# A decoder block's cross-attention loop: value products in fours, the output turn as transposes, context laid out transposed

**Trace summary.** The page is one execution under the profiler, slowest core; times in us unless marked ns, Lnnn a source line. Parts: engine busy times, 40 slices in busy tenths (PEclk is TensorE's granted clock), DMA queues, the critical chain, the costliest instruction groups (busy, mean ns, idle before and its releaser), DMA issues.

```text
span 940.0 us, 16818 instructions
## 1 busy us (share of the span) xinstructions
PE 736.7 (78%) x5580; PEld 494.1 (53%) x5580; DVE 667.9 (71%) x1632; ACT 582.2 (62%) x774; POOL 470.1 (50%) x568
## 2 busy tenths in 40 slices
PE   3345678778778866589999999999993299999970
PEld 2134446545555534344545545454442299999970
DVE  4769999999999926677778787887725255555544
ACT  2426889889999981126674664755562267677740
POOL 2226796796795842131031533525237356566660
PEclk9755555556556556559999998999996599999995
DMA  9960000000000011333200100000004222222228
GB/s 299 336 193 0 1 1 1 1 1 1 1 1 1 1 45 25 106 112 108 68 7 18 47 7 29 16 10 25 4 21 135 58 61 77 76 73 80 78 60 226
DMA packets 66084, 56.63 MB, mean 60 GB/s; under 512 B 9712, under 2 KB 61296, under 8 KB 65872
## 3 DMA queue, kind: packets, MB, share of 16 engines
q1 hardware_dynamic: 56720, 43.04, 16.1%
q0 software_dynamic: 5056, 10.43, 3.3%
q10 hardware_dynamic: 4224, 2.10, 0.9%
HBM read 25.97 MB, written 29.57 MB: 59 GB/s over the span
## 4 chain that ended last, share of the span: by engine, by line
PE 47%; DVE 23%; issue 11%; POOL 9%; ACT 6%; DMA 4%; ACTq 1%; DVEq 0%; SPq 0%; POOLq 0%
PE slot L1207 5%; PE ops L1147 4%; PE slot L941 4%; DVE X_junk L1426 4%; DVE S_YZ L1356 4%; PE slot L1122 4%; DVE S_FB L1327 4%; PE bps L1220 3%; PE ops L1220 3%; POOL B_ROW L410 3%; PE tps L1108 3%; DVE S_YZ L1345 3%; PE slot L1130 2%; POOL rows L646 2%; PE ops L964 2%
## 5 line engine op out<-in xcount | busy, mean ns | idle before, releaser
L558 POOL TENSOR_TENSOR S_YZ<-S_YZ 128x512 f32<-128x512 f32 x128 | 189.6, 1515 | 64.3 <-ACT S_YZ L720 64.3
L1426 DVE CUSTOM_DVE_ANT_0 X_junk<-tps,X_MB 128x512 bf16<-128x512 f32 x256 | 166.7, 689 | 56.6 <-PE tps L1108 54.6
L806 ACT ACTIVATE X_W<-slot 128x1024 f32<-128x1024 f32 x128 | 130.8, 1024 | 106.7 <-PE slot L1130 106.6
L668 POOL DMA_INDIRECT picks<-F_ROUT,F_GOAL x94 | 101.6, 1080 | 75.8 <-DVE F_ROUT L1663 57.2
L941 PE MATMUL slot<-S_UQT,S_UKT 32*128 32x256 f32 x256 | 81.2, 477 | 62.0 <-DVE S_YZ L1345 60.5
L1108 PE MATMUL tps<-X_KFT,X_QFT 24*128 24x512 f32 x256 | 96.2, 545 | 9.4 <-DVE X_MX L1426 5.8
L1356 DVE SCALAR_TENSOR_TENSOR S_YZ<-S_YZ 128x1024 f32<-128x1024 f32 x64 | 103.1, 1632 | 0.0
L941 PEld LDWEIGHTS slot<-S_UQT,S_UKT 32*128 32x128 f32 x256 | 54.8, 299 | 89.3 <-DVE S_YZ L1345 70.3
L1327 DVE TENSOR_SCALAR S_FB<-slot 128x512 f32<-128x512 f32 x112 | 74.9, 684 | 17.5 <-PE slot L945 16.7
L945 PE MATMUL slot<-S_GQT,S_GKT 32*128 32x256 f32 x256 | 82.7, 442 | 0.0
L1122 PE MATMUL slot<-X_MBT,ident_bf 128*128 128x512 bf16 x256 | 80.5, 397 | 0.2 <-ACT X_W L806 0.2
(11 more groups left out here) (273 smaller groups left out, 1597.8 us busy)
## 6 DMA issues: line engine op xcount, KB each, us to landing
rows<-S_blank SPq DMA_DIRECT2D x17, 1040.0 KB, 12.3
F_RIN<-rows SPq DMA_DIRECT2D x47, 130.0 KB, 2.1
B_W<-w1T SPq DMA_DIRECT2D x16, 256.0 KB, 4.8
B_base<-w2T SPq DMA_DIRECT2D x16, 256.0 KB, 5.1
B_base<-ctx SPq DMA_DIRECT2D x8, 256.0 KB, 5.1
F_ZT<-picks SPq DMA_DIRECT2D x8, 256.0 KB, 8.5
F_ZT<-picks ACTq DMA_DIRECT2D x8, 256.0 KB, 9.0
picks<-F_ROUT,F_GOAL POOLq DMA_INDIRECT x94
```

Of the source, the lines that this page charges most:

```text
L558: g.tensor_tensor(Y[:, n % YR], Y[:, n % YR], Zr[:, n % ZR], ALU.add).then_inc(f_rdy, 1)
L806: act.activation(W[:, at:at + 2, 2 * j:2 * j + 2, :].rearrange("p h t n -> p h (t n)"), E_BANKS[k % 2][:, :, :], ACT.Exp, scale=SCALE).the ...
L1426: dve.tensor_tensor_reduce(out=junk[:, i, :], in0=tps[i][:, :], in1=MB[:, c % 2, t, :], scale=1.0, scalar=-3.0e38, op0=ALU.add, op1=ALU.ma ...
```

**Starting point.**

| what | value |
|---|---|
| time, median of 3 runs | 944.23 us (942.56 to 944.72) |
| the profiled execution: its time, its span | 941.7 us, 940.0 us |
| TensorE (PE) busy | 736.7 us, 78% of the span |
| VectorE (DVE) busy | 667.9 us, 71% |
| ScalarE (ACT) busy | 582.2 us, 62% |
| GpSimd (POOL) busy | 470.1 us, 50% |

**Reference program.**

```python
def softmax_attention(q, k, v, mask, Wq, bq, Wk, bk, Wv, bv, Wo, bo):     # 16 heads of 8
    qh = (q @ Wq.T + bq).reshape(B, S, H, D_K).transpose(0, 2, 1, 3)
    kh = (k @ Wk.T + bk).reshape(B, -1, H, D_K).transpose(0, 2, 1, 3)
    vh = (v @ Wv.T + bv).reshape(B, -1, H, D_K).transpose(0, 2, 1, 3)
    scores = jnp.where(mask, jnp.einsum('bhqd,bhkd->bhqk', qh, kh) / np.sqrt(D_K), -1e9)
    out = jnp.einsum('bhqk,bhkd->bhqd', softmax(scores, axis=-1), vh)
    return out.transpose(0, 2, 1, 3).reshape(B, S, D_MODEL) @ Wo.T + bo

x = x + hyperbolic_self_attention(layernorm(x))               # 8 batches of 256 x 128
x = x + softmax_attention(layernorm(x), ctx, ctx, mask, ...)  # ctx: 8 batches of 512 x 128
x = x + expert_layer(layernorm(x))   # 16 experts, the 4 best of -|x-key|^2 + x.rw + rb, weighted
```

**Patch.** The context comes from the host already transposed, so the items `ctx`, their copies by ScalarE and the tile `ctxT` go. The value products come 4 a half-step (`KEYS_AT`). The turn becomes two items, `turn0` and `turn1`, of four full transposes each instead of eight selecting matmuls; the logits become an item of their own, `lg`; each half-step holds one item, and `n3` moves from the last half-step to the third of the next batch. The copy of the values moves from VectorE to GpSimd, the mask of the keys (`mask_k`) from VectorE to ScalarE, and `choose` is split in two. GpSimd's sends of a batch are split in two groups of four, on either side of a batch's boundary.

```diff
-        CT = over_base(2 * TM * D).rearrange("p (k t d) -> p k t d", k=2, t=TM)
+        CT = over_base(2 * M).rearrange("p (k m) -> p k m", k=2)
...
-        T_FIRST = ((("ctx", 0), "m0"), (("kv0", 0), "m1"), (("kv1", 0), "m0"))
+        T_FIRST = ((("kv0", 0), "m1"), (("kv1", 0), "m0"))
         ROUND = ("e0", "e1", "e2", "e3", "t")
         T_NEXT = tuple((x, ROUND[i % 5]) for i, x in enumerate(
-            (("k0", 0), ("q0", 0), ("k1", 0), ("k2", 0), ("q1", 0), ("k3", 0), ("ctx", 1), ("kv0", 1), ("kv1", 1),
+            (("k0", 0), ("q0", 0), ("k1", 0), ("k2", 0), ("q1", 0), ("k3", 0), ("kv0", 1), ("kv1", 1),
              ("k0", 1), ("k1", 1), ("s0", 0), ("k2", 1), ("q0", 1), ("ks", 0))))
-        T_NEXT_AT = (-1, -1, -1, -1, -1, 0, 0, 1, 3, 6, 7, 9, 11, 13, 14)
-
-        T_LOOP = (("s1", 0, 0), ("k3", 1, 1), ("ctx", 2, 2), ("turn", -1, 3), ("kv0", 2, 4), ("q1", 1, 5),
-                  ("tr", -1, 6), ("kv1", 2, 7), ("proj", -1, 8), ("s0", 1, 10), ("k0", 2, 11), ("k1", 2, 12),
-                  ("q0", 2, 13), ("k2", 2, 14),
-                  ("n3", -1, 15))
-        T_TAIL = (("turn", B - 1), ("tr", B - 1), ("proj", B - 1), ("n3", B - 1), ("turn", B), ("tr", B))
-        ON_DVE = ("kv0", "kv1", "turn", "tr", "proj", "ks")
+        T_NEXT_AT = (-1, -1, -1, -1, -1, 0, 1, 3, 6, 7, 9, 11, 13, 14)
+
+        T_LOOP = (("s1", 0, 0), ("k3", 1, 1), ("n3", -2, 2), ("turn0", -1, 3), ("lg", -2, 4), ("q1", 1, 5),
+                  ("kv0", 2, 6), ("turn1", -1, 7), ("kv1", 2, 8), ("tr", -1, 9), ("s0", 1, 10), ("proj", -1, 11),
+                  ("k0", 2, 12), ("k1", 2, 13), ("q0", 2, 14), ("k2", 2, 15))
+        T_TAIL = (("turn0", B - 1), ("n3", B - 2), ("lg", B - 2), ("turn1", B - 1), ("tr", B - 1), ("proj", B - 1),
+                  ("n3", B - 1), ("lg", B - 1), ("tr", B))
+        ON_DVE = ("kv0", "kv1", "turn0", "turn1", "lg", "tr", "proj", "ks")
...
-                    sp.wait_ge(t_full, T_AT["ctx", c - 2] + 1)
-                    sp.dma_start(CT[:, p], ctx_t[c]).then_inc(c_in[p], 16)
+                    sp.wait_ge(t_full, T_AT["kv1", c - 2] + 1)
...
+            def values(c):
+
+                wait(g, pv_done, R * G * (c - 1))
+                g.wait_ge(*t_emptied("kv1", c))
+                g.tensor_copy(VX[:, c % 2, :, :, 0:8], heads(VST[:, :, :])).then_inc(vx_rdy, 1)
...
+            def send(c, tt):
+
+                p = c % 2
+                for j in range(TOPK):
+                    g.indirect_dma_start(out=rows[:, :], out_offset=bass.IndirectOffsetOnAxis(
+                        ap=IDX[:, p, tt, j:j + 1], axis=0), in_=ROW[:, p, tt, j, :], in_offset=None
+                        ).then_inc(sent[p], 16)
 
             for b in range(B):
                 if b + 1 < B:
                     q_features(b + 1, 1)
+                if b >= 3:
+                    send(b - 3, 1)
+                if b + 1 < B:
+                    values(b + 1)
                 if b + 2 < B:
                     k_features(b + 2)
                     q_features(b + 2, 0)
+                if b >= 2:
+                    send_ready(b - 2)
+                    send(b - 2, 0)
                 if b:
                     normal_rows(g, b - 1)
-                if b >= 2:
-                    send(b - 2)
-            send(B - 2)
-            send(B - 1)
+            send(B - 3, 1)
+            for c in (B - 2, B - 1):
+                send_ready(c)
+                send(c, 0)
+                send(c, 1)
 
...
             def out_copy_x(b, q):
                 act.wait_ge(pv_done, R * (b * G + 2 * q + 2))
-                if b and q == 0:
-                    act.wait_ge(t_full, T_AT["turn", b - 1] + 1)
+                if b:
+                    act.wait_ge(t_full, T_AT[("turn0", "turn1")[q], b - 1] + 1)
                 act.copy(OTX[:, q, :, :], ops[:, :, :]).then_inc(xo_rdy, 1)
+
+            def mask_k(c):
+
+                act.wait_ge(mt_in[c % 2], 16 * (c // 2 + 1))
+                if c >= 2:
+                    act.wait_ge(e_full, 2 * HS * (c - 1))
+                act.activation(MBT[:, c % 2], MT8[:, c % 2], ACT.Copy, bias=-BIG, scale=BIG).then_inc(mbt_rdy, 1)
...
                 for hs in range(HS):
                     weights_x(b, hs)
-                    if b and hs == 1:
+                    if b and hs == 3:
                         out_copy_x(b - 1, 1)
-                    if hs == 9:
+                    if hs == 11:
                         out_copy_x(b, 0)
-                    if b >= 2 and hs == 5:
+                    if b + 1 < B and hs == 2:
+                        mask_k(b + 1)
+                    if b >= 2 and hs == 6:
                         pick_weights(b - 2)
-                    if b and hs == 11:
+                    if b and hs == 13:
                         inverse_root(b - 1)
                     for (n, c), at in here:
                         if at == hs and n not in ON_DVE:
                             t_copy(n, c)
+            t_copy("n3", B - 2)
...
@@ -1027,15 +1052,11 @@
             def item(n, c):
                 p, dst = c % 2, t_bank(n, c)
                 wait(pe, *t_before(n, c))
-                if n == "ctx":
+                if n in ("kv0", "kv1"):
                     pe.wait_ge(c_in[p], 16 * (c // 2 + 1))
-                    for t in range(TM):
-                        ins = pe.transpose(dst[:, t * P:(t + 1) * P], CT[:, p, t, :], ident[:, :])
-                elif n in ("kv0", "kv1"):
-                    pe.wait_ge(*t_emptied("ctx", c))
                     for j in range(2):
                         t = int(n[2]) * 2 + j
-                        ins = pe.matmul(dst[:, j * N:(j + 1) * N], ctxT[:, t * P:(t + 1) * P], wkv_x[:, :],
+                        ins = pe.matmul(dst[:, j * N:(j + 1) * N], CT[:, p, t * P:(t + 1) * P], wkv_x[:, :],
                                         start=True, stop=True)
                 elif n in ("k0", "k1", "k2", "k3"):
                     g = int(n[1])
@@ -1062,21 +1083,19 @@
                     pe.wait_ge(row_rdy, TN * (c + 1))
                     for tt in range(TN):
                         ins = pe.transpose(dst[:, tt * P:(tt + 1) * P], ROW[:, c % 2, tt, 0, 0:D], ident[:, :])
-                elif n == "turn":
-                    if c < B:
-                        pe.wait_ge(xo_rdy, (c + 1) * 2)
-                    for q in range(2) if c < B else ():
+                elif n in ("turn0", "turn1"):
+                    q = int(n[4])
+                    pe.wait_ge(xo_rdy, 2 * c + q + 1)
+                    for tt in range(TN):
                         for g in range(2):
-                            for tt in range(TN):
-                                at = tt * 144 + (2 * q + g) * 36
-                                ins = pe.matmul(bps[:, at:at + 36], OTX[:, q, g, tt * P:(tt + 1) * P], sel[:, :],
-                                                start=True, stop=True)
-                    if c:
-                        pe.wait_ge(*t_emptied("n3", c - 1))
-                        pe.wait_ge(kw_rdy, 2)
-                        for tt in range(TN):
-                            ins = pe.matmul(bps[:, 288 + tt * E:288 + (tt + 1) * E], XT3[:, tt * P:(tt + 1) * P], kw[:, :],
-                                            start=True, stop=True)
+                            ins = pe.transpose(dst[:, (2 * tt + g) * P:(2 * tt + g + 1) * P],
+                                               OTX[:, q, g, tt * P:(tt + 1) * P], ident[:, :])
+                elif n == "lg":
+                    pe.wait_ge(*t_emptied("n3", c))
+                    pe.wait_ge(kw_rdy, 2)
+                    for tt in range(TN):
+                        ins = pe.matmul(dst[:, tt * E:(tt + 1) * E], XT3[:, tt * P:(tt + 1) * P], kw[:, :],
+                                        start=True, stop=True)
                 elif n == "tr":
                     for tt in range(TN) if c < B else ():
                         ins = pe.transpose(bps[:, tt * P:(tt + 1) * P], On[:, tt, :], ident[:, :])
@@ -1092,6 +1111,8 @@
                         ins = pe.matmul(bps[:, tt * P:(tt + 1) * P], OnT[:, tt * P:(tt + 1) * P], wo_x[:, :],
                                         start=True, stop=True)
                 ins.then_inc(t_full, 1)
+
+            KEYS_AT = (((0,), (1,), (2,), (3,)), ((), (0, 1), (2,), (3,)))
 
...
@@ -1132,22 +1153,21 @@
                         if tt == 1:
                             ins.then_inc(e_full, 1)
 
-            def product_x(b, g, half):
+            def product_x(b, g, t):
 
                 k = b * G + g
-                pe.wait_ge(e_rdy, 4 * k + 3 + half)
-                if half == 0:
+                pe.wait_ge(e_rdy, 4 * k + 3 + t // 2)
+                if t == 0:
                     if g == 0:
                         pe.wait_ge(vx_rdy, b + 1)
                     if g % 2 == 0:
-                        wait(pe, xo_rdy, b * 2 + g // 2)
-                for t in (2 * half, 2 * half + 1):
-                    for r in range(R):
```

(125 more changed lines are left out.)

**Forecast.** TensorE's own work and waits were taken to bound the loop over batches; work 7, waits 6 and ends 2 and 3 sum to 18 us, 944 - 18 = 926 us, range 911 to 940.

**Effect.** Run time went down by 2.9%.

The changed kernel takes 918.19 us (median of 10 runs, 914.42 to 920.65) against 945.48 us for the kernel before in the same comparison (10 runs): a ratio of 0.9705, 95% interval 0.9681 to 0.9730, 27.3 us less. The profiled execution took 915.95 us, its span is 914.2 us.

What follows compares the result with a forecast made beforehand.

Steps and rivals of the forecast that it cites:

- The direction and the place: Loop over batches: TensorE fills the time, busy 39.0 of 40 us; its work and waits count; faster at chance 0.84.
- The ends: Before the loop context items and copies go, about 2 us; after it four GpSimd sends move ahead of normalizing, 3 us.
- Work taken off: TensorE in the loop: context transposes go and the turn shortens, 1.1 us a batch, 7 us over the loop.
- the context's transposes: TensorE in the loop: four a batch at 0.165 us each go, 0.66 us a batch.
- a shorter turn: Turn with logits, 1.98 us a batch on the chain; eight transposes are 1.32 us, so about 0.4 us won.
- Waits: TensorE's maxima weight loads waiting for VectorE, 2.7 us a batch: about a third won back, 0.9 us a batch, 6 us.
- The way to slower: GpSimd's value copy behind four sends comes late, stalling VectorE, then TensorE: 28 us against 18 won, 954 us; slower at 0.10.

**Why the prediction was right, and where its sum was short.**

The forecast was 926 us, 911 to 940; the kernel took 918.19, 27.3 us less than before, where 18 had been summed. The direction and the place, TensorE's own time in the loop over batches, were right; the sum was short because the clock was missing from it and TensorE's work was priced at half of what it gave back. The ends were priced too high.

**The main cause.** TensorE fills the loop's time (39.57 of 40 us busy after the change), and the loop became 22.8 us shorter: a batch went from 38.25 to 34.36 us, 3.89 less. Of these 0.93 us are the clock, going by the one batch of the kernel before in which it never fell, 37.32 us. The other 2.96 us are TensorE's work and waits, and several parts share them: put back alone into the changed kernel, the context items cost 1.31 us a batch, the bunched products 1.08, the turn by selecting matmuls of 36 columns 0.86, the keys' mask and the value copy on VectorE 0.32. The turn of the outputs with the clock that fell behind it is the largest, up to 1.8 us, nearly half of the gain. With the value products back in bunches, the kernel took 921.29 us when it turned the outputs by full transposes and 937.14 us when it turned them by selecting matmuls: 15.9 us for the form of the turn alone, 2.16 us a batch, of which 0.86 is the turn's longer work and 1.30 goes with the clock (20.5 us at half clock in the loop against none).

**The missing term: the clock.** The prediction read a granted clock of 0.91 to 0.96 in the loop and took it as given, and its batch of 37.3 us, from one turn to the next, was the one without a fall: the two batches ahead of it, read in the same way, took 37.89 and 39.53 us. In the kernel before TensorE spent 17.1 us of the loop at half clock, and in the changed kernel none. If all that TensorE did in them took twice as long, that is 8.5 us; by the batches with and without a fall it is less, some 5 us, an estimate from the 0.27 us lost for each of them. Stretches of 2 us would have shown the fall right behind the turn's narrow instructions. From the changed kernel, neither the bunched products (921.29 us) nor the narrow turn in two items (923.91 us) brings the half clock back, and both together do (937.14 us). From the kernel before, spreading the products alone left 17.1 us of half clock and won 6.1 us. The full transposes were enough to keep the clock in every kernel that had them, but they were not tried in the kernel before by themselves. Spreading the products was enough with the narrow turn cut in two, and not with the turn in one item; those two kernels differ in other parts too, so the cut is the likely reason and not a shown one. Why narrow instructions are followed by half clock, and not behind every turn, stays open.

The Trainium skill (TensorE: Matmul & The Clock Gate, section "HAM oscillation — how this bites in real kernels") puts a clock that falls again and again inside a kernel down to gaps in which TensorE waits for data. Three of the four falls in this trace do not agree: in the 2 us ahead of the falls at 498, 535 and 573 us TensorE's records fill 2.00 of 2.00 us, and no gap stands there. The fourth, at 655 us, does follow a gap, of 0.93 us.

**Work taken off: 1.1 us a batch forecast, about twice that measured.** The forecast added the context's transposes (0.66 us) and a shorter turn (0.4). Two errors. The turn's 1.98 us was taken to hold the logits too; it did not, as this part of the chain of waits of the kernel before shows, where the logits (L1078) follow with 0.43 us of their own:

```profile
495.47 1.98 PE bps L1072 x16
497.45 0.43 PE bps L1078 x4
```

With the narrow turn put back alone a batch grew by 0.86 us, against the 0.4 forecast. The context items were priced at their transposes, 0.66 us; put back alone they cost 1.31 us a batch (923.87 us in all), since each item also hands the one bank over. That kernel holds two items in one half-step, so 1.31 may be more than they cost in the kernel before.

**Waits: 0.9 us a batch forecast, up to 1.4 measured.** The forecast was that spreading the products and moving work off VectorE win back a third of the waits for the row maxima. The waits of the maxima's weight loads fell from 17.5 to 10.3 us in 240 us. With the products bunched again a batch grew by 1.08 us; with the keys' mask and the value copy on VectorE again by 0.32 us. The prediction did not part the two; together they are 1.40, and VectorE's work is by far the smaller.

**The ends: 5 us forecast, at most 3.0 measured.** Ahead of the loop 2 us were to come from the context items and their copies. The first exponential starts at 420.7 us in both kernels, so they are not seen; the other kernels start it between 415.5 and 422.1 us with nearly the same code ahead, so 2 us could not be told there. Behind the loop 3 us were to come from four sends that move ahead of the normalizing of rows. They do: from the start of that normalizing to GpSimd's last send it is 36.1 us before (701.56 to 737.69) and 32.0 after (681.59 to 713.56). But the normalizing, which waits for VectorE's inverse roots in both kernels, starts 3.8 us ahead of the last exponential in the kernel before and only 1.0 us ahead of it in the changed one. So 1.3 us are left: the last send starts 32.3 us after the last exponential before and 31.0 after. The end of the span came 3.0 us closer to the last exponential; where the other 1.7 us come from was not followed, and kernels with the same code behind the loop differ there by 1.8 us.

**The way to slower did not come.** It was that GpSimd, with the value copy queued behind four sends, comes late in every batch and holds up VectorE and then TensorE, for 954 us. GpSimd did wait 7.6 us in 240 for the products before it could copy the values, but VectorE's wait for the keys' and values' items is 0.5 us; nobody was held up.

**How far the parts add up.** By the batch: context items 1.31, bunches 1.08, clock 0.93, narrow turn 0.86, VectorE's work 0.32, together 4.50 us, against 3.89 between the kernels. The parts overlap: what one takes away is partly room that another would have filled. Which of them gives up the 0.6 us was not tried, nor were the logits' own item, the split of `choose` and the two groups of sends put back by themselves.

**What to carry to other kernels.**

Before pricing a change in a stage that TensorE fills, cut the stage into stretches of 1 or 2 us and look at the granted clock: 0.96 over 40 us was here 3.4 us at half clock behind one group of instructions, and six such falls cost some 8 to 10 us in one of the kernels. Price a fall by passes of the loop with and without it: 3.4 us at half clock cost 0.57 us of a batch in the kernel before and 1.4 in the one with bunched products and the narrow turn. Small items that share one bank cost their work and a hand-over: here 1.31 us a batch for 0.66 us of transposes, put as a second item into a half-step. Where two causes may act only together, undo each and both: here the two alone lost 8.8 us and together 18.9.

**What the runs showed of the hardware that was not expected.**

The granted clock fell while TensorE's records showed it busy without a gap, behind 16 matmul instructions of 36 columns in a row (1.98 us) that the logits' four of 16 columns follow, and stayed at half for 3.4 us, once for 6.8; with 8 of them at a time it fell only in the kernel whose half-steps around them held no value products; with eight full transposes in two items it did not fall in any of the four kernels that had them (the change itself, products bunched, mask and copy on VectorE, context items). It did not follow every such turn: in the kernel before, 3 of 7 turns had it right behind them.
